# Gelu and the two halves of h: two 512-column chunks per instruction in place of one

### What is the reference?

```python
x = L0_attn_x                                        # (8, 512, 128) f32
x = x + attention(_layernorm(x), W, b)               # first half
x = x + ffn(_layernorm(x), w_up, w_down)             # second half

def ffn(x, w_up, w_down):
    h = jax.nn.gelu(_ternary_linear(x, w_up), approximate=False)    # 512 features
    return _ternary_linear(h, w_down)

def _ternary_linear(x, w):     # weights -1, 0, 1; x divided by its RMS
    alpha = jnp.mean(jnp.abs(w))
    w_q = jnp.sign(w) * (jnp.abs(w) > 0.5 * alpha)
    x_norm = x / (jnp.sqrt(jnp.mean(x * x, axis=-1, keepdims=True)) + 1e-8)
    return jnp.einsum('bsd,fd->bsf', x_norm, w_q)
```

### Which lines change?

The four psS banks become one PSUM tensor of four banks. Gelu, h_hi and h_lo each treat two banks, 128x1024, in one instruction and count their semaphores by two; so there are two of each in a step in place of four. The order on ScalarE becomes Gelu 0, h_hi 0, Gelu 1, h_hi 1 over the pairs. On VectorE mean_square stands between the two h_lo of a pair each, where it stood after the first of four. TensorE's and GpSimd's programs are unchanged; their waits for single chunks now open by pairs.

```diff
--- before.py
+++ after.py
@@ -140,7 +140,8 @@
 
         psT = psum("psT", [P, TOKENS])
         psV = psum("psV", [P, TILES, D])
-        psS = [psum(f"psS{i}", [P, TOKENS]) for i in range(4)]
+        psS_all = psum("psS_all", [P, 4, TOKENS])
+        psS = [psS_all[:, i, :] for i in range(4)]
         psO = psum("psO", [P, TILES, D])
         psQ = psum("psQ", [P, TOKENS])
         psW = psQ
@@ -345,17 +346,19 @@
                 act.wait_ge(vs_ready, s + 1)
                 nc.scalar.copy(v_hi[:, s % 2, :, :], v_s[:, s % 2, 0:P_SPLIT, :]).then_inc(vhi_ready, 1)
 
-            def gelu(s, c):
-
-                act.wait_ge(up_done, 4 * (s - A_END) + c + 1)
-                nc.scalar.activation(psS[c][:, :], psS[c][:, :], ACT.Gelu, scale=1.0 / S_N).then_inc(gelu_done, 1)
-
-            def h_head(s, c):
+            def gelu(s, k):
+
+                act.wait_ge(up_done, 4 * (s - A_END) + 2 * k + 2)
+                h = psS_all[:, 2 * k:2 * k + 2, :]
+                nc.scalar.activation(h, h, ACT.Gelu, scale=1.0 / S_N).then_inc(gelu_done, 2)
+
+            def h_head(s, k):
                 g = s - A_END
-                act.wait_ge(gelu_done, 4 * g + c + 1)
+                act.wait_ge(gelu_done, 4 * g + 2 * k + 2)
                 if g >= 2:
                     act.wait_ge(down_done, g - 1)
-                nc.scalar.mul(h_hi[:, s % 2, c, :], psS[c][:, :], S_H).then_inc(hhi_ready, 1)
+                nc.scalar.mul(h_hi[:, s % 2, 2 * k:2 * k + 2, :], psS_all[:, 2 * k:2 * k + 2, :],
+                              S_H).then_inc(hhi_ready, 2)
 
             augment_weights()
             weight_sums()
@@ -381,15 +384,11 @@
                 if A_END + 1 < s < B_END - 1:
                     x_head(s + 1)
                 gelu(s, 0)
+                h_head(s, 0)
                 gelu(s, 1)
-                gelu(s, 2)
-                h_head(s, 0)
-                h_head(s, 1)
                 if s == A_END + 1:
                     x_head(s + 1)
-                gelu(s, 3)
-                h_head(s, 2)
-                h_head(s, 3)
+                h_head(s, 1)
 
         @block.gpsimd
         def _(pool):
@@ -585,14 +584,15 @@
                 dve.wait_ge(den_ready, n - A_END + 1)
                 nc.vector.reciprocal(rstd[:, u, :], den[:, u, :]).then_inc(rstd_ready, 1)
 
-            def h_rest(s, c):
+            def h_rest(s, k):
                 g = s - A_END
-                dve.wait_ge(hhi_ready, 4 * g + c + 1)
+                dve.wait_ge(hhi_ready, 4 * g + 2 * k + 2)
                 if g >= 2:
                     dve.wait_ge(down_done, g - 1)
-                nc.vector.scalar_tensor_tensor(out=h_lo[:, s % 2, c, :], in0=h_hi[:, s % 2, c, :],
-                                               scalar=-1.0 / S_H, in1=psS[c][:, :], op0=ALU.mult,
-                                               op1=ALU.add).then_inc(hlo_ready, 1)
+                nc.vector.scalar_tensor_tensor(out=h_lo[:, s % 2, 2 * k:2 * k + 2, :],
+                                               in0=h_hi[:, s % 2, 2 * k:2 * k + 2, :], scalar=-1.0 / S_H,
+                                               in1=psS_all[:, 2 * k:2 * k + 2, :], op0=ALU.mult,
+                                               op1=ALU.add).then_inc(hlo_ready, 2)
 
             def mean_square(s):
 
@@ -749,8 +749,6 @@
             ternary(1)
             h_rest(A_END, 0)
             h_rest(A_END, 1)
-            h_rest(A_END, 2)
-            h_rest(A_END, 3)
             token_stats(A_END + 4)
             for s in range(A_END + 1, B_END - 1):
                 if s > A_END + 1:
@@ -760,12 +758,10 @@
                 h_rest(s, 0)
                 mean_square(s - 1)
                 h_rest(s, 1)
-                h_rest(s, 2)
                 if s == A_END + 1:
                     x_rest(s + 1)
                 if s + 3 < B_END:
                     combine_stats(s + 3)
-                h_rest(s, 3)
                 if s + 4 < B_END:
                     token_stats(s + 4)
                 if s == A_END + 1:
@@ -773,10 +769,8 @@
                 rms_reciprocal(s - 1)
                 add_ffn(s - 1)
             h_rest(B_END - 1, 0)
+            mean_square(B_END - 2)
             h_rest(B_END - 1, 1)
-            mean_square(B_END - 2)
-            h_rest(B_END - 1, 2)
-            h_rest(B_END - 1, 3)
             rms_reciprocal(B_END - 2)
             add_ffn(B_END - 2, range(0, 2))
             last_mean_square(0)
```

### What did one profiled run look like?

One profiled execution on the slowest core, in us unless ns is written; L12 is line 12 of the kernel. 1 busy time (PEld: TensorE's weight loads), 2 busy tenths in 40 slices (PEclk: granted clock), 3 DMA queues, 4 the chain that ended last, 5 costly groups with the idle time before them and its releaser, 6 DMA issues.

```text
span 128.9 us, 3395 instructions
## 1 busy us (share of the span) xinstructions
PE 117.1 (91%) x1209; PEld 87.3 (68%) x1209; DVE 115.2 (89%) x416; ACT 87.4 (68%) x187; POOL 88.3 (69%) x149
## 2 busy tenths in 40 slices
PE   4896988999999999999997977999998989999990
PEld 1252545959678595875956762997886868697980
DVE  2899889899799998999989969699999999988993
ACT  3092393968959598694984899909694949596500
POOL 2349888098797988888899668563969697603340
PEclk9999999999999999999999999999999999999998
DMA  3992000000000000000000000001111102020204
GB/s 107 305 373 90 3 0 5 0 0 0 5 3 3 0 5 0 0 3 0 5 0 0 0 0 5 0 0 39 50 39 48 46 35 84 5 81 5 84 0 163
DMA packets 3040, 5.12 MB, mean 40 GB/s; under 512 B 464, under 2 KB 848, under 8 KB 3024
## 3 DMA queue, kind: packets, MB, share of 16 engines
q1 hardware_dynamic: 2880, 4.92, 10.6%
q10 hardware_dynamic: 144, 0.00, 0.1%
HBM read 2.82 MB, written 2.10 MB: 38 GB/s over the span
## 4 chain that ended last, share of the span: by engine, by line
DVE 42%; ACT 19%; PE 13%; issue 11%; POOL 10%; DMA 2%; DVEq 0%; POOLq 0%
ACT prob L336 10%; DVE psQ L551 8%; DVE xT_lo L527 5%; DVE bn L496 5%; DVE h_lo L593 4%; ACT p_hi L342 4%; DVE x L620 4%; POOL xn L427 3%; POOL rms L448 3%; PE psO L865 3%; DMA x<-in_x 2%; DVE v_lo L571 2%; DVE mv L509 2%; DVE on_diag L604 2%; DVE v_s L564 2%
## 5 line engine op out<-in xcount | busy, mean ns | idle before, releaser
L427 POOL TENSOR_SCALAR xn<-x,nmean,rstd 128x128 f32<-128x128 f32 x56 | 25.5, 468 | 8.6 <-DVE rstd L586 6.8
L336 ACT ACTIVATE prob<-psS,nbias,scl 128x512 f32<-128x512 f32 x32 | 24.5, 776 | 5.0 <-DVE nbias L556 4.9
L433 POOL TENSOR_TENSOR p_lo<-prob,p_hi 128x512 f16<-128x512 f32 x18 | 20.3, 1159 | 5.3 <-ACT p_hi L342 5.3
L593 DVE SCALAR_TENSOR_TENSOR h_lo<-h_hi,psS 128x512 f16<-128x512 f16 x32 | 20.7, 679 | 1.9 <-ACT h_hi L358 1.8
L551 DVE TENSOR_REDUCE psQ<-psS 128x1 f32<-128x512 f32 x32 | 20.7, 690 | 0.7 <-PE psS L835 0.7
L351 ACT ACTIVATE psS<-psS 128x512 f32<-128x512 f32 x32 | 17.7, 597 | 1.2 <-PE psS L880 1.2
L358 ACT ACTIVATE h_hi<-psS 128x512 f16<-128x512 f32 x32 | 17.7, 623 | 0.0
L496 DVE BATCH_NORM_STATS2 bn<-x 128x6 f32<-128x128 f32 x64 | 13.7, 278 | 1.9 <-DMA x<-in_x 1.9
L849 PE MATMUL psO<-v_hi,p_hi 128*128 128x128 f16 x72 | 13.3, 220 | 0.9 <-DVE v_lo L571 0.8
L879 PE MATMUL psS<-xT_hi,tern 128*128 128x512 f16 x32 | 12.2, 380 | 1.6 <-DVE h_lo L593 1.6
L415 POOL TENSOR_TENSOR root<-mv,p_half 128x8 f32<-128x8 f32 x8 | 13.1, 1638 | 0.7
(11 more groups left out here) (148 smaller groups left out, 339.1 us busy)
## 6 DMA issues: line engine op xcount, KB each, us to landing
x<-in_x SPq DMA_DIRECT2D x8, 256.0 KB, 5.1
out<-x SPq DMA_DIRECT2D x7, 256.0 KB, 2.0
ffn_w<-in_w_up_t SPq DMA_DIRECT2D x1, 256.0 KB, 4.4
ffn_w<-in_w_down_t SPq DMA_DIRECT2D x1, 256.0 KB, 4.6
out<-x SPq DMA_DIRECT2D x2, 128.0 KB, 1.7
w_nat<-in_w SPq DMA_DIRECT2D x1, 192.0 KB, 2.9
b_col<-in_b_cols ACTq DMA_DIRECT2D x1, 1.5 KB, 3.0
```

The costliest lines, as they stand in the source:

```text
L336: nc.scalar.activation(prob[:, s % 2, j, :], psS[j][:, :], ACT.Exp, bias=nbias[:, j:j + 1], scale=scl[:, EXP_SCALE:EXP_SCALE + 1], accum_o ...
L427: last = nc.gpsimd.tensor_scalar(xn[:, u, t * D:(t + 1) * D], x[:, n % GROUPS, t * D:(t + 1) * D], nmean[:, u, t:t + 1], rstd[:, u, t:t + ...
L433: nc.gpsimd.tensor_tensor(p_lo[:, s % 2, j, :], prob[:, s % 2, j, :], p_hi[:, s % 2, j, :], ALU.subtract).then_inc(plo_pool, 1)
L593: nc.vector.scalar_tensor_tensor(out=h_lo[:, s % 2, c, :], in0=h_hi[:, s % 2, c, :], scalar=-1.0 / S_H, in1=psS[c][:, :], op0=ALU.mult, op ...
```

### How fast was the old version?

| what | value |
|---|---|
| time, median of 3 runs | 130.66 us (130.59 to 130.69) |
| the profiled execution | 130.68 us, span 128.9 us |
| PE busy | 117.1 us (91%) |
| DVE busy | 115.2 us (89%) |
| ACT busy | 87.4 us (68%) |
| POOL busy | 88.3 us (69%) |
| h_lo, L593, DVE, 128x512, x32 | 20.7 us, mean 679 ns |
| Gelu, L351, ACT, 128x512, x32 | 17.7 us, mean 597 ns |
| h_hi, L358, ACT, 128x512, x32 | 17.7 us, mean 623 ns |
| chain that ended last | DVE 42%, ACT 19%, PE 13%, issue 11%, POOL 10% |

### What was expected?

VectorE was taken to set the pace in the second half. Terms: -0.5 (steady periods) - 0.6 (gap) + 0.25 (later hand-over) + 0.35 (tail) = -0.5 us, giving 130.15 us, range 129.4 to 130.9.

### Faster or slower?

The edit cost 2.4% of the run time.

| | before | after |
|---|---|---|
| time, median of 4 runs | 130.63 us (130.59 to 130.69) | 134.07 us (133.34 to 136.11) |
| ratio after/before | | 1.0244, 95% interval 1.0168 to 1.0321 |
| profiled execution, span | 130.68 us, 128.9 us | 133.34 us, 131.5 us |
| DVE busy | 115.2 us | 114.7 us |
| ACT busy | 87.4 us | 87.3 us |

The change made the kernel slower, by 1.7 to 3.2%.

A forecast was written before the change was run, and what follows sets the result against it.

The forecast's parts named there:

- The saving on VectorE: Steady periods of the second half: paired h_lo saves about 0.12 us per group, -0.5 us over four periods.
- ScalarE's slack: Steady stage: ScalarE has room; the first h_hi pair is there by about 102.2 us, before VectorE wants it at 102.65.
- The first failed step: First overlap: the group before hands over chunk 2 later, its h_lo pair ending 0.2 to 0.3 us later; +0.25 us.
- The second failed step: First overlap: the second chunk's h_lo moves into VectorE's 1.01 us gap before mean_square; -0.6 us.
- the prediction's first sentence: Second half: VectorE sets the pace there; a steady period is 6.40 us without an idle row on VectorE.
- The third: Last group: Gelu's wait for a second chunk and the pairing move mean_square and the tail by about +0.35 us.
- The prediction's rival: Longer steps make VectorE wait in steady periods, the gap only moves, both ends cost: 131.2 us; slower had chance 0.18.

### Why was the prediction wrong?

**The cause.** The kernel forecast at 130.15 us took 134.07, and 133.34 at full clock. What it lost is the early hand-over: TensorE, ScalarE and VectorE pass four chunks round through four PSUM banks, and with two chunks to a hand-over each waits for the second of a pair. With the old 512-column instructions, but in the new order and with every consumer waiting for both chunks of a pair, the kernel took 133.34 us in its full-clock execution as well, with a ratio of 1.0244 (1.0186 to 1.0302). So the wide instructions are not the loss; order and waits were not taken apart. With the pairs in steps 10 to 13 alone it took 130.98 us, 1.0008 times the kernel before (0.9987 to 1.003); with the pairs in steps 10 to 15, 131.97. So the start of the second half makes about 1.4 us of the loss, the end about 1.0, and the middle gives nothing back. The rest of the median, 134.07 - 133.34 = 0.7 us, comes from two executions of 134.76 and 136.11 us at mean clocks of 0.982 and 0.975; how much of that is the clock is not settled.

**The saving on VectorE was right, but did not last.** The prediction took 0.06 us off each pair of h_lo, 0.12 for a round of 6.40 us, and counted four rounds for 0.5 us. The rounds measured 6.30. But the kernel before has only two rounds of 6.40 from one first h_lo to the next, 89.85 to 96.25 to 102.65; the two behind them take 5.88 and 5.38. So the term was too large, and the pairs in steps 10 to 13 alone gave none of it: 130.98 us against 130.7. The Trainium skill says in "VectorE: DVE Perf Modes", Rules for kernel authors, to minimize the op count of chained VectorE instructions; the trace agrees for VectorE's own time, where 1.14 us stand for two times 0.60, but not for the kernel's. In step 13 VectorE had already waited 0.16 us for GpSimd's roots. With mean_square and combine_stats, which feed them, behind a pair, it waited 0.37 and 0.28 us there, and the round, from one xT_lo to the next, rose from 5.72 to 6.10. The prediction had seen that mean_square would come 0.5 us later and took it to be free, as GpSimd would still be normalizing.

**ScalarE's slack was right in the steady rounds and was not the question at the ends.** The forecast was that the first pair of h_hi would still come before VectorE wants it. In steps 11 and 12 it did. Where the second half starts, ScalarE has no slack: before the change it ran without a pause from 75 to 83 us, and VectorE waited for its h_hi 1.09, 0.20 and 0.17 us, which became 1.51, 0.81 and 0.40.

**The first failed step is the size of the hand-over at the start.** The prediction had the second half's first group hand over its chunk 2 later, as h_lo would end later as a pair. It put this at 0.2 to 0.3 us; TensorE's third up-projection chunk of step 9 came 1.54 us later and mean_square of step 8 1.37. The sum lacked that the delays add up along the chain: Gelu's table load waits 0.31 us for the second chunk, each h_hi must wait for the end of its Gelu, h_lo starts when both chunks of h_hi are done, and its pair then frees two banks at its end instead of one halfway. By the starts of the instructions, the first h_lo of step 8 came 0.46 us later and the first bank's matmul 0.98, the second pair of h_lo 1.01 and its bank's matmul 1.54. TensorE's waits for free banks grew from 1.37 + 0.28 to 2.32 + 0.92 us.

**The second failed step is the 0.6 us that moving h_lo into VectorE's gap was to give.** The second chunk's h_lo was to run while VectorE waits for TensorE ahead of mean_square. VectorE did catch up 0.65 us (from 1.37 late to 0.72), and lost 0.69 one step later waiting for h_hi. The gap of 1.01 us before mean_square was no reserve of the kernel: TensorE, for which VectorE waits there, had no idle time from 82 to 97 us, so its later start came through whole: the up projection of step 10 began 1.38 us later, and h_hi and h_lo hang on it. That VectorE sets the pace in all of the second half, the prediction's first sentence, is what was wrong.

**The third is the tail, put at 0.35 us and measured at about 1.0.** It held Gelu's wait and the later mean_square in the last group. It lacked step 14, where the first h_lo now waits 0.47 us for h_hi and 0.4 us arise. And it lacked TensorE, which had no idle time at the end before: now it waits 0.30 us for a pair of h_lo in the up projection of step 15 and 0.46 for the next pair ahead of the last sums of squares, and VectorE's last mean_square waits 0.54 for TensorE.

**The prediction's rival**, a slower kernel because both ends cost and nothing comes back, was put at 131.2 us; it had the sign and the place, and a fifth of the size (0.5 of 2.7 us). Nothing came back, as it said, but by another way: in the rounds of steps 11 and 12 VectorE did not wait for h_hi. It did so in step 10, behind the late start, and in step 14.

### What carries over to other kernels?

An instruction over two chunks saves its fixed cost once, here 0.06 us on VectorE, and delays everything that could have begun after the first chunk; where engines pass chunks round through the same few banks, price the loop at its start and at its end, chunk by chunk, before the saving in the middle. An idle gap of the engine that seems to bound the stage is worth something only if the engine it waits for has idle time as well: read the busy time of all engines in that stretch. If wide instructions are wanted, put them where the consumer is late anyway, and look at what stands behind them in the same queue: in steps 10 to 13 here they cost nothing clear of the noise, and gave nothing either.

### What did the hardware show?

One Gelu over two PSUM banks took 1013 ns against 597 for one bank, so 416 for the further 512 columns, and h_lo 1220 against 679: crossing a bank within an instruction had no price that these rows show. But ScalarE gained nothing from half as many instructions, since each h_hi starts 0.17 us later behind its own Gelu than a Gelu behind an h_hi of the other pair (1.09 against 0.92). It is the dependence and not Gelu that takes the time: in step 9 an xT_hi that needs no Gelu started 0.94 us behind one of the same size (82.07 to 83.01).

TensorE's clock fell in several of these kernels, although TensorE idled only for a while between two dense stretches. With h_lo alone in pairs it idled 2.46 us and 0.37 us, and the granted clock was then 0.5, that is 1.2 GHz, from about 80 to 83.5 us; 512-column matmuls started 0.41 to 0.42 us apart instead of 0.21 to 0.22. The Trainium skill has, in "TensorE: Matmul & The Clock Gate", Wait — 56ns, not 53.3ns?, start-to-start times of 426.7 and 215.7 ns for 512 columns at the two levels, and the trace agrees. The length of the idle time does not order these cases: with Gelu and h_hi alone in pairs TensorE idled 1.72 and 0.83 us, and the clock was 1.2 GHz from 81 to 84 us; in the profiled execution of the change it idled 2.32 and 0.92 us and kept its clock. Of the change's four executions two had a mean clock of 1.0 and two of 0.982 and 0.975; where in these two it fell was not traced. With ten matmuls in the first gap all four had 0.998 to 1.0. What decides it stays open.
